# A slot table stored by expert instead of by position, and a longer run of warm-up matmuls, in a fused scan and mixture-of-experts kernel

**Trace summary.** How to read it: one execution, slowest core, us unless ns; L and a number is a source line. 1 busy time by engine, 2 the same in 40 slices (tenths; PEclk the granted TensorE clock), 3 DMA queues, 4 the chain that set the end, 5 groups by cost and what they waited for, 6 DMA issues and landing times.

```text
span 831.7 us, 10809 instructions
## 1 busy us (share of the span) xinstructions
PE 715.2 (86%) x3378; PEld 424.5 (51%) x3378; DVE 562.9 (68%) x908; ACT 442.8 (53%) x737; POOL 558.2 (67%) x506
## 2 busy tenths in 40 slices
PE   3269879789679999768997978999999999999983
PEld 2144434444335546334553534544478777877731
DVE  6987999999999988999998899957200000000046
ACT  3488978899645789844655845531022222222213
POOL 2697899899778889858979975640644444443335
PEclk9769999999989999979999999999999999999997
DMA  6455111113000021300001410018049999999497
GB/s 223 153 190 204 39 39 38 39 41 102 25 26 27 13 66 52 113 25 27 27 21 43 140 38 1 1 51 354 2 154 334 338 335 340 340 345 339 118 345 269
DMA packets 40524, 111.79 MB, mean 134 GB/s; under 512 B 7856, under 2 KB 7856, under 8 KB 36384
## 3 DMA queue, kind: packets, MB, share of 16 engines
q1 hardware_dynamic: 33312, 100.74, 34.5%
q0 software_dynamic: 7168, 10.53, 5.7%
HBM read 88.55 MB, written 22.73 MB: 134 GB/s over the span
## 4 chain that ended last, share of the span: by engine, by line
PE 57%; DVE 20%; POOL 9%; issue 7%; ACT 4%; DMA 2%; DVEq 0%; SPq 0%; POOLq 0%; ACTq 0%
PE ps_sum L638 14%; PE ps_misc L534 12%; PE ps_ht L509 8%; DVE arena L916 7%; PE ps_sum L595 6%; PE ps_ht L647 6%; POOL arena L1237 6%; DVE y L926 2%; PE ps_misc L509 2%; PE ps_ht L534 1%; PE ps_dA L534 1%; PE ps_sum L534 1%; DVE onep L964 1%; PE ps_misc L553 1%; PE ps_dA L625 1%
## 5 line engine op out<-in xcount | busy, mean ns | idle before, releaser
L916 DVE TENSOR_TENSOR_SCAN arena<-ps_dA,arena 128x512 f32<-128x512 f32 x256 | 304.2, 1212 | 23.5 <-PE ps_ht L509 10.7
L719 ACT ACTIVATE ps_dA<-arena,nA 128x512 f32<-128x512 f32 x256 | 177.2, 692 | 126.4 <-DVE arena L916 124.3
L509 PEld LDWEIGHTS ps_ht<-ident,arena 128*128 128x128 f32 x1024 | 123.4, 145 | 170.6 <-issue 107.8
L509 PE MATMUL ps_ht<-ident,arena 128*128 128x128 f32 x1024 | 162.4, 284 | 41.3 <-DVE y L926 30.5
L1237 POOL TENSOR_TENSOR arena<-xnT,arena 128x512 f32<-128x512 f32 x128 | 164.4, 1305 | 26.6 <-DVE arena L916 23.2
L1237 POOL TENSOR_TENSOR arena<-arena 128x512 f32<-128x512 f32 x128 | 160.6, 1277 | 29.8 <-DVE arena L916 29.1
L595 PE MATMUL ps_sum<-arena,ident 128*128 128x512 f32 x256 | 134.8, 609 | 0.0
L1172 DVE TENSOR_TENSOR arena<-arena,ps_sum 128x192 f32<-128x192 f32 x32 | 11.3, 355 | 172.1 <-ACT arena L839 172.1
L638 PE MATMUL ps_sum<-arena 128*128 128x96 f32 x1024 | 120.0, 276 | 0.3 <-issue 0.3
L638 PEld LDWEIGHTS ps_sum<-arena 128*128 128x128 f32 x1024 | 116.9, 192 | 0.9 <-issue 0.9
L1317 POOL DMA_INDIRECT ffn_rows<-arena,slots x32 | 45.5, 1423 | 97.6 <-ACT arena L846 97.3
(11 more groups left out here) (269 smaller groups left out, 833.7 us busy)
## 6 DMA issues: line engine op xcount, KB each, us to landing
arena<-in_wexp SPq DMA_DIRECT2D x32, 1536.0 KB, 8.8
arena<-b_rows SPq DMA_DIRECT2D x64, 256.0 KB, 3.3
ffn_rows<-y SPq DMA_DIRECT2D x4, 1024.0 KB, 5.9
x_rows<-nrm SPq DMA_DIRECT2D x4, 1024.0 KB, 6.3
arena<-ffn_rows SPq DMA_DIRECT2D x8, 512.0 KB, 10.9
out<-arena SPq DMA_DIRECT2D x8, 512.0 KB, 3.7
ffn_rows<-shout SPq DMA_DIRECT2D x14, 256.0 KB, 2.2
xall<-in_x SPq DMA_DIRECT2D x3, 1024.0 KB, 8.4
```

The lines of the kernel that those rows point to most:

```text
L509: last = nc.tensor.transpose(dst[0:src(j).shape[1], j * width:j * width + k], src(j), ident[0:k, 0:k])
L719: nc.scalar.activation(ps_dA[u % DA_RING], delta[b % 2][:, dt, :], ACT.Exp, scale=nA[:, dt, n:n + 1]).then_inc(dA_ready, 1)
L916: nc.vector.tensor_tensor_scan(h[:, s % 2, dt], ps_dA[u % DA_RING], dbx[:, s % 2, dt, :], 0.0, ALU.mult, ALU.add).then_inc(h_ready, 1)
```

**Starting point.**

| | before |
|---|---|
| time, median of 3 runs | 834.0 us |
| the profiled execution's own time | 833.55 us |
| its span | 831.7 us |
| TensorE busy | 715.2 us (86%) |
| VectorE busy | 562.9 us (68%) |
| ScalarE busy | 442.8 us (53%) |
| GpSimd busy | 558.2 us (67%) |
| mean granted clock of TensorE | 0.962 |

**Reference program.**

```python
x = x + layernorm(mamba(layernorm(x)))      # selective scan: N = 16 states, 512 steps, D = 512
x = x + layernorm(moe(layernorm(x)))        # 32 experts, top 4 of each of T = 2048 tokens

# moe, cut to what matters
C = ceil(1.25 * T / E)                       # 80 slots for each of E = 32 experts
topk_idx, topk_w = router(x)                 # sigmoid scores, 8 groups, the best 3 kept, the best 4 experts
pos = arange(T * K) - group_start[e_sorted]  # place of a pair in its expert's queue
valid = pos < C
dest = e_sorted * C + where(valid, pos, 0)
Xp = x[slots_token].reshape(E, C, D)
Y = einsum('eci,eid->ecd', silu(Xp @ W_gate) * (Xp @ W_up), W_down)
out = zeros(T, D).at[slots_token].add(Y.reshape(E * C, D) * slots_w[:, None])
out = out + (silu(x @ shared_gate.T) * (x @ shared_up.T)) @ shared_down.T
```

**Patch.** Four things are changed. `WARM` goes from 1 to 6. The table in DRAM is ordered by expert and then by position (`e * 80 + c`) instead of by position and then by expert (`c * 32 + e`), so both the fill at the start and the load into `slots` address it with a stride. `destine` computes the places in the new order, with as many operations. `hidden_up` of the last batch but one (b = 2) runs for its third part at slot (16, 0) instead of (15, 3), and for its fourth part at (17, 0) instead of (17, 2).

```diff
-WARM = 1
+WARM = 6
...
-                    sp.dma_start(slot_table.rearrange("(c e) k -> c e k", c=CAP), slots[:]).then_inc(filled, 16)
+                    sp.dma_start(slot_table.rearrange("(e c) k -> c e k", c=CAP), slots[:]).then_inc(filled, 16)
...
-                    sp.dma_start(slots[:], slot_table.rearrange("(c e) k -> c e k", c=CAP)).then_inc(slots_loaded, 16)
+                    sp.dma_start(slots[:], slot_table.rearrange("(e c) k -> c e k", c=CAP)).then_inc(slots_loaded, 16)
...
-                then(nc.vector.scalar_tensor_tensor(out=dest[:, :, :], in0=over[:, :, :], scalar=float(E), in1=topf[:, :, 0:K],
+                then(nc.vector.scalar_tensor_tensor(out=dest[:, :, :], in0=topf[:, :, 0:K], scalar=float(CAP), in1=over[:, :, :],
                                                     op0=ALU.mult, op1=ALU.add))
...
-                nc.vector.tensor_scalar(desti[:, k, :], dest[:, :, :].rearrange("p a k -> p (a k)"), -float(E), None, ALU.add)
+                nc.vector.tensor_scalar(desti[:, k, :], dest[:, :, :].rearrange("p a k -> p (a k)"), -1.0, None, ALU.add)
...
-                if (n, j) in ((12, 0), (14, 0), (15, 3) if b == B - 2 else (16, 0), (17, 2) if b == B - 2 else (18, 0)):
+                if j == 0 and n in ((12, 14, 16, 17) if b == B - 2 else (12, 14, 16, 18)):
                     hidden_up(b, (n - 11) // 2)
```

**After the run.** The kernel now needs 0.82% more time.

| | before | after |
|---|---|---|
| time, median of 8 runs | 834.07 us (833.55 to 835.92) | 840.69 us (838.24 to 844.44) |
| ratio to before, 95% interval | | 1.0082 [1.0065, 1.0098] |
| the profiled execution's own time, span | 833.55, 831.7 us | 845.34, 843.5 us |
| mean granted clock | 0.962 | 0.952 |

The change makes the kernel 6.6 us slower by the medians (a ratio of 1.0079), 5.4 to 8.2 us by the recorded interval. All 28 recorded executions of the changed kernel lie between 838.24 and 845.34 us, with a median of 840.98. The profiled one is the slowest of them: its span is 11.8 us longer than that of before, so where those 11.8 us arose has to be sorted into what the change does and what one execution happened to get.

A forecast was written before the change was run, and what follows sets the result against it. TensorE's gapless chain at the hand-over to the experts was taken to set the end. 834.0 + 8 (table load, covering the 4.3 us warm-up) + 0.6 (vector order) gave 842.6 us, range 838.3 to 850.

The forecast's parts named there:

- Whatever delays the first expert matmul delays the end: At the hand-over to the experts: TensorE's chain of waits has no gap, so any delay there moves the kernel's end.
- The expert loop: In the expert part after the hand-over: the loop keeps its 5.58 us per expert.
- The two terms don't add, the larger counts: Before the experts: the longer warm-up, 4.3 us and over by 612, lies inside the table load's wait, about +8 us.
- The warm-up's own size: On TensorE's chain before the experts: two instructions become twelve, 10 x 0.43 = 4.3 us more.
- the price of a small piece: In the slot table's load: 160 pieces per engine at 0.03 to 0.09 us each, 5 to 14 us against 1.6 before.
- The number of pieces: In the slot table's load: 80 partitions read 32 8-byte pieces each, 2560 instead of 80 contiguous rows, 160 per engine.
- The warm-up buys nothing, the clock is already at full: At the warm-up before the experts: granted clock already 1.00 throughout, so the extra matmuls gain nothing.
- The order of the hidden product costs 0.6 us: Last batch but one: the product stands ahead of an addition that used to fill its wait, on the chain: +0.6 us.
- The sum: Whole kernel: 834.0 + 8 for the table load + 0.6 for the vector order = about 842.6 us.
- short wait: TensorE's wait, in which its clock might drop, adding 2 to 4 us beyond the summed forecast.

**Why the time came out in the forecast range, and where the reasoning failed.**

The main cause is the longer warm-up. Ten more matmul instructions of 0.43 us, 4.3 us, stand on TensorE's own chain between the last shared down-projection and the first expert, where TensorE had almost nothing to wait for: the eight transposes behind the short warm-up took 0.85 us, 0.56 behind the long one. With the warm-up lengthened alone the kernel took 841.05 us against 835.49 beside it, ratio 1.0054 [1.0035, 1.0073], and the stretch from the warm-up to the third expert's transposes grew from 5.76 to 9.93 us, the same as in the whole change.

**"Whatever delays the first expert matmul delays the end" was right.** The expert loop kept its 5.6 us per expert, as forecast (from 624.13 to 629.72 us in the changed kernel's chain), TensorE stayed without a gap, and from the third expert's transposes to the end it was 219.5 us, 219.2 before.

**"The two terms don't add, the larger counts" was right, but the wrong one was called the larger.** The prediction took the strided load for 8 us and let the warm-up vanish in its wait. The load took 3.0 us to landing instead of 1.6. With the table's order changed alone, TensorE stood for both first gathers and the stretch grew by 0.8 us, to 6.52; with the whole change it was 9.93, no longer than with the warm-up alone. It is the load's delay that lies inside the warm-up. Taking the longer warm-up out of the whole change gave back 3.3 us of that stretch, where the prediction's account wanted nothing back. The time went to 838.78 us, ratio 1.0036 [1.0017, 1.0054], against 1.0082 [1.0065, 1.0098] for the whole change in the first comparison and 1.0053 [1.0028, 1.0078] when that was repeated beside other runs of the kernel before. The interval of the repeat overlaps that of the short warm-up, so it is the trace, and not the time alone, that shows this step. The warm-up's own size was forecast well: 4.3 us for a measured 4.17.

**The failed step is the price of a small piece.** An 8-byte piece of the table's load was set at 0.03 to 0.09 us of a DMA engine, with the 0.11 us per packet of a queue of mostly 2 KB rows as the nearest row; that price did not carry over. It made 8 us more of the load. Measured, 2480 more packets cost 1.4 us more to landing. Spread evenly over 16 engines, which is an estimate, that is 155 for each, 1.4 / 155 = 0.009 us a piece; even if all of the 3.0 us to landing went into 160 pieces, it would be 0.019. The number of pieces was forecast rightly. The Trainium skill, "DMA: Bandwidth & Descriptors", section "Why a DMA increments its semaphore by 16 and not by 1", says that one descriptor moves one contiguous run of the last dimension. The trace agrees: a run is here the 8 bytes of one entry, and there are 4960 packets more for the two transfers, 2 x (2560 - 80).

**"The warm-up buys nothing, the clock is already at full" was right.** The granted clock was 1.00, that is 2.4 GHz, on both sides of it in both kernels. With the new table and the short warm-up TensorE stood for 0.43 to 0.69 us at a time there, and the next group of 32 expert matmuls still took 3.59 us, the length of later groups.

**"The order of the hidden product costs 0.6 us" was right as a step.** One addition moved behind the product, and the last batch's transposes came 9.37 to 9.39 us behind it instead of 8.73, in all four profiles with the new order and in none with the old. Timed alone, the new order read 1.0022 [1.0003, 1.0041], 0.3 to 3.4 us, which does not tell 0.64 from more.

**The sum.** The two steps that count are 4.17 + 0.64 = 4.8 us. The prediction had 8 + 0.6. The measured 6.6 us lay between, so the range held the time although its largest term had the wrong source. That is luck: a load forecast at ten times its cost on the path (8 us for 0.8) stood where the 4.2 us of the warm-up should have stood. In the repeat, beside other runs of before, the same change cost 4.3 us by the medians (840.98 against 836.72, ratio 1.0053 [1.0028, 1.0078]), which fits 4.8; the first comparison's interval begins at 5.4 and does not quite.

**What fills the rest of the first comparison is not settled.** Part of the first comparison is the kernel before, whose 8 runs there had a median of 834.07 us, while 30 and 13 runs in the other two, taken on two different chips, had 835.49 and 836.72. A drop of the clock to 1.2 GHz behind the longer wait, worth 1.63 us, was seen in both profiles of the whole change; it was absent from the two other profiles with the new order and from all four with the old. The prediction had allowed 2 to 4 us for a drop in TensorE's "short wait"; in the wait for the first gathers none came. The whole change with the old order took 841.2 us, no less than the 840.98 with the new; seven runs of each do not resolve what the drop costs on average. The 5.1 us that the changed kernel's profile had lost before the last scan ended follow no part of the change: that stretch took 540.7 to 546.5 us over eight profiles, in no order of the edits, and the profile with the new table, the new order and the short warm-up was the shortest. The slower fill of the table is not their source either, since at 162.7 us, long after it, the two kernels were level. The changed kernel was 2.75 us late at 453 us, and the rest came behind that, where the granted clock was 0.93 from 450 to 500 us and 0.93 from 500 to 550, against 0.96 and 1.00 in the kernel before. Why the clock was lower there is open.

**What to carry to other kernels.**

Before pricing a slower wait and a longer filler that overlap, work out both arrival times from rows; the later one alone counts, and which it is decides what to undo. Warm-up matmuls were paid at almost their full price here (4.17 of 4.3 us), where the engine already ran at full clock and nothing kept it waiting. A layout that breaks a 20 KB transfer into 2560 pieces cost 1.4 us to landing and 0.8 us on the path, and nothing there once the longer warm-up covered it: worth avoiding when the contiguous order is free, but no catastrophe at this size.

**What the runs showed of the hardware that was not expected.**

- An 8-byte piece of a strided load cost about 0.009 us of a DMA engine (an estimate: 1.4 us for 155 more on each of 16), against 0.11 us per packet of a queue of mostly 2 KB rows. The strided store of the same pieces, among other fills of 0.5 MB and less, landed in 9.5 us instead of 4.4.
- The scan part varied by 5.8 us between eight profiled executions, and the kernel before by 7.8 us over 30 runs (832.65 to 840.47), with the granted clock between 0.951 (in the slowest of these runs) and 0.962 (in the fastest). After the same wait of 2.6 us at the same place, the clock fell in two of four executions; after 1.97 us there, with the old order, it fell in none of four. The Trainium skill, "TensorE: Matmul & The Clock Gate", section "What's actually happening", says that the point at which the clock rises at the start of a kernel's matmuls varies between runs of one kernel. No run here measures that; the traces show a like variation in where the clock falls.
